# The prologue of a conditioned transformer block: another order of loads, smaller weight parts, identity products

**Profile.** The page is one execution under the profiler, slowest core; times in us unless marked ns, Lnnn a source line. Parts: engine busy times, 40 slices in busy tenths (PEclk is TensorE's granted clock), DMA queues, the critical chain, the costliest instruction groups (busy, mean ns, idle before and its releaser), DMA issues.

```text
span 659.4 us, 20554 instructions
## 1 busy us (share of the span) xinstructions
PE 647.0 (98%) x8462; PEld 615.7 (93%) x8462; DVE 458.4 (70%) x896; ACT 309.7 (47%) x553; POOL 244.3 (37%) x325
## 2 busy tenths in 40 slices
PE   5999999999999999999999999999999999999997
PEld 5889999999999999999999999999999999999797
DVE  5685957849487593957849486684957759496775
ACT  3575626436363444616435362544626345462542
POOL 1224334333442534334334432533344344433431
PEclk9999999999999999999999999999999999999999
DMA  8544142432414234151433414234241433424101
GB/s 271 167 129 127 50 113 80 143 95 95 111 64 124 83 127 111 67 137 35 143 95 108 101 69 129 71 132 106 95 112 53 126 91 126 97 74 131 50 2 49
DMA packets 98850, 67.46 MB, mean 102 GB/s; under 512 B 55056, under 2 KB 93392, under 8 KB 98832
## 3 DMA queue, kind: packets, MB, share of 16 engines
q1 hardware_dynamic: 98832, 67.21, 34.8%
HBM read 44.25 MB, written 22.94 MB: 102 GB/s over the span
## 4 chain that ended last, share of the span: by engine, by line
PE 94%; DVE 2%; ACT 1%; DMA 1%; POOL 1%; SPq 1%; issue 0%; DVEq 0%; POOLq 0%
PE dense L387 81%; PE scores L387 5%; PE att L387 4%; PE probs_t_ps L387 2%; PE dense L429 2%; DMA qk<-in_L_cond_W_mod_dram 1%; PE probs_t_ps L472 0%; DVE probs L870 0%; ACT probs_t L716 0%; DVE h_lo L937 0%; DVE row_max L865 0%; ACT gelu L708 0%; SPq L318 0%; POOL x L1245 0%; POOL o_buf L1243 0%
## 5 line engine op out<-in xcount | busy, mean ns | idle before, releaser
L387 PE MATMUL dense<-h_hi,wqkv_hi 128*128 128x256 f32 x512 | 148.7, 290 | 0.0
L387 PE MATMUL dense<-h_hi,wqkv_lo 128*128 128x256 f32 x512 | 145.2, 284 | 0.0
L387 PE MATMUL dense<-h_lo,wqkv_hi 128*128 128x256 f32 x512 | 145.2, 284 | 0.0
L673 ACT ACTIVATE qk<-dense 128x512 f32<-128x512 f32 x128 | 75.7, 592 | 122.0 <-PE dense L387 119.0
L387 PEld LDWEIGHTS dense<-h_hi,wqkv_hi 128*128 128x128 f32 x512 | 98.5, 192 | 2.0 <-issue 0.8
L387 PEld LDWEIGHTS dense<-h_lo,wqkv_hi 128*128 128x128 f32 x512 | 98.6, 192 | 0.0
L387 PEld LDWEIGHTS dense<-h_hi,wqkv_lo 128*128 128x128 f32 x512 | 98.4, 192 | 0.0
L1229 POOL TENSOR_TENSOR probs<-probs,row_inv 128x512 f32<-128x512 f32 x64 | 74.9, 1189 | 59.0 <-DVE row_inv L878 59.0
L387 PE MATMUL dense<-w_hi,g_hi 128*128 128x256 f32 x256 | 74.0, 289 | 0.0
L387 PE MATMUL dense<-h_hi,w_hi 128*128 128x256 f32 x256 | 72.8, 284 | 0.3 <-DVE h_lo L937 0.2
L387 PE MATMUL dense<-wout_hi,att_hi 128*128 128x256 f32 x256 | 72.6, 284 | 0.0
(11 more groups left out here) (116 smaller groups left out, 1612.3 us busy)
## 6 DMA issues: line engine op xcount, KB each, us to landing
probs_t<-turned_rows SPq DMA_DIRECT2D x112, 128.0 KB, 2.8
gate<-gate_rows SPq DMA_DIRECT2D x64, 128.0 KB, 3.1
turned_rows<-xn SPq DMA_DIRECT2D x14, 512.0 KB, 2.6
turned_rows<-probs SPq DMA_DIRECT2D x14, 512.0 KB, 2.7
x_ln<-in_x_dram SPq DMA_DIRECT2D x18, 256.0 KB, 3.0
x_res<-in_x_dram SPq DMA_DIRECT2D x16, 256.0 KB, 2.7
features<-x_ln SPq DMA_DIRECT2D x60, 64.0 KB, 1.8
h<-features SPq DMA_DIRECT2D x60, 64.0 KB, 2.5
```

The costliest lines, as they stand in the source:

```text
L387: return nc.tensor.matmul(ps, a, b, start=start, stop=stop)
L673: nc.scalar.activation(dst, src, ACT.Copy).then_inc(made, 1)
```

**Starting point.**

| what | value |
|---|---|
| time, median of 3 runs | 661.88 us (661.82 to 661.93) |
| time of the profiled execution | 661.22 us |
| span of the profiled execution | 659.4 us |
| TensorE (PE) busy | 647.0 us, 98% |
| VectorE (DVE) busy | 458.4 us, 70% |
| ACT busy | 309.7 us, 47% |
| GpSimd (POOL) busy | 244.3 us, 37% |
| share of PE in the chain that ended last | 94% |
| granted TensorE clock, mean | 1.00 |

**Reference program.**

```python
mod = silu(c) @ W_mod + b_mod                  # c: 64 x 256, one row for each batch
sh_msa, sc_msa, g_msa, sh_mlp, sc_mlp, g_mlp = split(mod, 6)
x = x + g_msa * attention(layernorm(x) * (1 + sc_msa) + sh_msa)     # W_qkv, W_out, b_out; 16 heads of 64
x = x + g_mlp * ff(layernorm(x) * (1 + sc_mlp) + sh_mlp)            # gelu(x @ W1 + b1) @ W2 + b2, 1024 wide
# x: 64 batches x 64 tokens x 256 features, float32
```

**Modification.** The loads are put in another order: x's first rows follow the condition, then both biases as rows (20 rows of 128 values, which TensorE transposes and VectorE copies), then the first modulation's weights in two halves, and w_qkv in six column parts instead of four; the second step's x stands ahead of the gates' weights. VectorE adds the shift of the first step, which GpSimd did. TensorE multiplies the identity by itself eight times in three places, with results that nothing reads. The transpose of the second step's rows moves ahead of the gates' product.

```diff
+        bias_cols = sb("bias_cols", [P, 6 * DC + MC])
+        bmod_col, b1_col = bias_cols[:, 0:6 * DC], bias_cols[:, 6 * DC:]
+        bias_rows = gate1[0:6 * DC + MC, 0, 0:P]
...
-        Q_PARTS, K_PARTS, V_PARTS = 2, 3, 4
+        COLUMNS = [(0, DIM, stage_q), (DIM, HALF, stage_q), (HALF, INNER, stage_q),
+                   (INNER, INNER + HALF, stage_k), (INNER + HALF, 2 * INNER, stage_k), (2 * INNER, 3 * INNER, stage_v)]
...
+        Q_PARTS, K_PARTS, V_PARTS = 3, 5, 6
...
             sp.dma_start(c_in, cond).then_inc(cond_in, 16)
-            sp.dma_start(wmod1, wmod_v[:, :, 0, 0:2, :].rearrange("p c s n -> p c (s n)")).then_inc(wmod1_in, 16)
...
             load_x(0, Turn(1, 0))
-            sp.dma_start(bmod_col[:, :], b_mod.rearrange("(m p) -> p m", p=P),
-                         allow_slow_non_contiguous=True).then_inc(bmod_in, 16)
+            sp.dma_start(bias_rows[0:6 * DC, :], b_mod.rearrange("(m p) -> m p", p=P)).then_inc(bias_in, 16)
+            sp.dma_start(bias_rows[6 * DC:, :], b1.rearrange("(m p) -> m p", p=P)).then_inc(bias_in, 16)
+            for half, section in enumerate((SC1, SH1)):
+                sp.dma_start(wmod1[:, :, section * DIM:(section + 1) * DIM], wmod_v[:, :, 0, section, :]).then_inc(wmod1_in[half], 16)
...
-            sp.dma_start(stage_q, wqkv_v[:, :, 0:INNER]).then_inc(stage_in[0], 16)
+            load_columns(0)
+            load_columns(1)
             sp.dma_start(wmod2, wmod_v[:, :, 1, 0:2, :].rearrange("p c s n -> p c (s n)")).then_inc(wmod2_in, 16)
-            sp.dma_start(stage_k, wqkv_v[:, :, INNER:2 * INNER]).then_inc(stage_in[1], 16)
+            for i in range(2, K_PARTS):
+                load_columns(i)
+            load_x(1, Turn(2, 1))
...
-            sp.dma_start(stage_v, wqkv_v[:, :, 2 * INNER:]).then_inc(stage_in[2], 16)
-            load_x(1, Turn(2, 1))
+            load_columns(K_PARTS)
...
-            sp.dma_start(b1_col[:, :], b1.rearrange("(m p) -> p m", p=P),
-                         allow_slow_non_contiguous=True).then_inc(consts_in, 16)
+            sp.wait_ge(w_hi_made, Q_PARTS)
...
+            def keep_busy(n):
+
+                for _ in range(n):
+                    pe_mm(dense[2][:, 0, 0:P], ident[:, :], ident[:, :], True, True)
+
             pe.wait_ge(filled, 4)
+            keep_busy(3)
             pe.wait_ge(cond_in, 16)
...
+            keep_busy(4)
+            pe.wait_ge(bias_in, 32)
+            n = 6 * DC + MC
+            nc.tensor.transpose(s_ps[1][:, 0:n], bias_rows, ident[0:n, 0:n]).then_inc(mod_ps, 1)
...
+            pe.wait_ge(wmod1_in[0], 16)
+            modulation(av_ps[0], wmod1, range(DC, 2 * DC))
+            pe.wait_ge(wmod1_in[1], 16)
+            modulation(av_ps[1], wmod1, range(DC))
...
             rows1_transposed(first, EARLY_BANK["ln1t0"])
+            keep_busy(1)
             pe.wait_ge(wmod2_in, 16)
-            modulation(pt_ps, wmod2)
-            for u in range(4):
-                if u % 2 == 0:
-                    split(1 + u // 2)
+            modulation(pt_ps, wmod2, range(2 * DC))
+            for u in range(6):
+                split((1, 2, 3, 3, 4, 4)[u])
                 project_qk(u, first, EARLY_BANK)
+            rows1_transposed(Turn(2, 1), EARLY_BANK["ln1t1"])
...
-            for u in range(4, 8):
-                if u == 6:
-                    rows1_transposed(Turn(2, 1), EARLY_BANK["ln1t1"])
+            for u in range(6, 8):
...
-            dve.wait_ge(mod_made, 2)
             scale1(0, first)
+            dve.wait_ge(mod_made, 2)
+            dve.wait_ge(scaled1, 1)
+            hv = h1[:, :, :].rearrange("p c (b k) -> p c b k", b=NB)
+            nc.vector.tensor_tensor(hv, hv, mod_t[:, SH1, :, 0:NB].unsqueeze(3).to_broadcast([P, DC, NB, SEQ]), ALU.add).then_inc(h1_made, 1)
             split_low(0)
...
             ln1_root(first)
+            ln1_root(Turn(2, 1))
             pool.wait_ge(mod_made, 2)
-            shift1(0, first)
-            ln1_root(Turn(2, 1))
```

More of the change, by code:

```diff
@@ L142, in dit_block_kernel @@
         b2_bc = sb("b2_bc", [P, DIM])
-        b1_col = sb("b1_col", [P, MC])
         mod_t = sb("mod_t", [P, 4, DC, BATCH])
         ident = sb("ident", [P, P])
-        bmod_col = sb("bmod_col", [P, 6 * DC])
+        bias_cols = sb("bias_cols", [P, 6 * DC + MC])
+        bmod_col, b1_col = bias_cols[:, 0:6 * DC], bias_cols[:, 6 * DC:]
         minus_half = sb("minus_half", [P, TILES])
@@ L192, in att_bank @@
             return s_ps[b] if t == 1 and in_loop(this) else av_ps[b]
-        cond_in, bmod_in, wmod1_in, wmod2_in, gates_w_in, consts_in = sem("cond_in"), sem("gates_w_in"), sem("bmod_in"), sem("wmod1_in"), sem("wmod2_in"), sem("consts_in")
-        stage_in, small_in, w_hi_made, w_lo_made = sems("stage_in", 3), sems("small_in", 3), sem("w_hi_made"), sem("w_lo_made")
+        cond_in, bias_in, wmod2_in, gates_w_in, consts_in = (sem(n) for n in ("cond_in", "bias_in", "wmod2_in", "gates_w_in", "consts_in"))
+        wmod1_in = sems("wmod1_in", 2)
+        stage_in, w_hi_made, w_lo_made = sems("stage_in", 6), sem("w_hi_made"), sem("w_lo_made")
         filled = sem("filled")
-        c_exp_made, silu_step, c_t_done = sem("c_exp_made"), sem("silu_step"), sem("c_t_done")
-        silu_t_made, mod_ps, mod_made, gates_made = sem("silu_t_made"), sem("mod_ps"), sem("mod_made"), sem("gates_made")
+        c_exp_made, silu_step = sem("c_exp_made"), sem("silu_step")
+        mod_ps, mod_made = sem("mod_ps"), sem("mod_made")
         x_in, xres_in, gate1_in, gate2_in, stored = (sem(n) for n in ("x_in", "xres_in", "gate1_in", "gate2_in", "stored"))
@@ L227, in dit_block_kernel @@
         gates_v = gate_rows.rearrange("(s t b) g d -> s b g t d", t=TILES, b=2)
[L231 to L234, removed]
-        Q_PARTS, K_PARTS, V_PARTS = 2, 3, 4
+        COLUMNS = [(0, DIM, stage_q), (DIM, HALF, stage_q), (HALF, INNER, stage_q),
+                   (INNER, INNER + HALF, stage_k), (INNER + HALF, 2 * INNER, stage_k), (2 * INNER, 3 * INNER, stage_v)]
+        PARTS = [(wqkv_hi[:, :, m:n], wqkv_lo[:, :, m:n], stage[:, :, m % INNER:(n - 1) % INNER + 1], stage_in[i], 16)
+                 for i, (m, n, stage) in enumerate(COLUMNS)]
+        Q_PARTS, K_PARTS, V_PARTS = 3, 5, 6
         by_rows = [(w, src, slice(i, i + 2), slice(0, DIM)) for w, src in (((wout_hi, wout_lo), w_out),) for i in range(0, PAIRS, 2)]
@@ L242, in dit_block_kernel @@
             stage = small_stages[i % 3].rearrange("p (c n) -> p c n", c=chunks.stop - chunks.start)
-            PARTS.append((hi[:, chunks, cols], lo[:, chunks, cols], stage, small_in[i % 3], 16 * (i // 3 + 1)))
+            PARTS.append((hi[:, chunks, cols], lo[:, chunks, cols], stage, stage_in[i % 3], 16 * (i // 3 + 2)))
             small_sources.append(src.rearrange("(c p) n -> p c n", p=P)[:, chunks, cols])
@@ L311, in load_small, with load_columns @@
                     sp.wait_ge(w_lo_made, V_PARTS + i - 2)
-                sp.dma_start(PARTS[V_PARTS + i][2], small_sources[i]).then_inc(small_in[i % 3], 16)
+                sp.dma_start(PARTS[V_PARTS + i][2], small_sources[i]).then_inc(stage_in[i % 3], 16)
             load_x(0, Turn(1, 0))
-            sp.dma_start(bmod_col[:, :], b_mod.rearrange("(m p) -> p m", p=P),
-                         allow_slow_non_contiguous=True).then_inc(bmod_in, 16)
+            sp.dma_start(bias_rows[0:6 * DC, :], b_mod.rearrange("(m p) -> m p", p=P)).then_inc(bias_in, 16)
+            sp.dma_start(bias_rows[6 * DC:, :], b1.rearrange("(m p) -> m p", p=P)).then_inc(bias_in, 16)
+            for half, section in enumerate((SC1, SH1)):
+                sp.dma_start(wmod1[:, :, section * DIM:(section + 1) * DIM], wmod_v[:, :, 0, section, :]).then_inc(wmod1_in[half], 16)
             wqkv_v = w_qkv.rearrange("(c p) n -> p c n", p=P)
-            sp.dma_start(stage_q, wqkv_v[:, :, 0:INNER]).then_inc(stage_in[0], 16)
+            def load_columns(i):
+                m, n, _ = COLUMNS[i]
+                sp.dma_start(PARTS[i][2], wqkv_v[:, :, m:n]).then_inc(PARTS[i][3], 16)
+            load_columns(0)
+            load_columns(1)
             sp.dma_start(wmod2, wmod_v[:, :, 1, 0:2, :].rearrange("p c s n -> p c (s n)")).then_inc(wmod2_in, 16)
-            sp.dma_start(stage_k, wqkv_v[:, :, INNER:2 * INNER]).then_inc(stage_in[1], 16)
+            for i in range(2, K_PARTS):
+                load_columns(i)
+            load_x(1, Turn(2, 1))
             for g in range(2):
@@ L323, in _ @@
             sp.dma_start(gate_bias, b_mod.rearrange("(g s n) -> g s n", g=2, s=3)[:, 2, :].partition_broadcast(BATCH)).then_inc(gates_w_in, 16)
-            sp.dma_start(stage_v, wqkv_v[:, :, 2 * INNER:]).then_inc(stage_in[2], 16)
-            load_x(1, Turn(2, 1))
+            load_columns(K_PARTS)
             sp.dma_start(bout_bc[:, :], b_out.partition_broadcast(P)).then_inc(consts_in, 16)
             sp.dma_start(b2_bc[:, :], b2.partition_broadcast(P)).then_inc(consts_in, 16)
```

(77 more changed lines are left out.)

**Forecast.** TensorE was taken to set the time. First projection 3.6 us earlier plus 0.9 us of half-rate products gave 4.5 us, less 0.3 us for VectorE and ACT: 657.7 us, between 656.0 and 660.3.

**After the run.** Run time stayed within half a per cent, down by 0.14%.

The changed kernel takes 660.85 us (median of 22 runs, 660.08 to 662.09), the kernel before 661.90 (661.02 to 662.85) beside it. The ratio is 0.9986, with a 95% interval of 0.9979 to 0.9992: faster by 0.14%, about 0.9 us, where 4.2 us were forecast.

A forecast was written before the change was run, and what follows sets the result against it.

The forecast's parts named there:

- 12.4 was forecast: End of the prologue: the first projection starts at 12.4 us instead of 15.99, 3.6 us earlier.
- That TensorE bounds the kernel, so that what the prologue saves moves the end: Whole kernel: TensorE is busy 98% of the span, so prologue savings move the end if the first step keeps it fed.
- The 0.3 us that the forecast took off for more work on VectorE and ACT behind the earlier start: Behind the earlier start: extra work on VectorE and ACT may return 0.3 us of the win.
- The identity products raise the rate early, so that the modulations take 2 to 2.5 us: Prologue on TensorE: if identity products raise the rate early, both modulations take about 2 to 2.5 us instead of 3.65.
- the case that the rate rises no earlier: Prologue on TensorE: the first projection starts near 13.8 us and only 2.2 us is won; no chance given.
- No projection goes at half rate any more, which gives back 0.9 us: First 48 projection products: they took 6.65 us against 5.74 at 0.12 us each; about 0.9 us is given back.
- The second modulation's weights land near 9 us: Prologue loads: with some 0.5 MB less and no four-byte pieces ahead, these weights land near 9 us.
- The first modulation starts near 5.7 us: Prologue on TensorE: the first modulation still starts near 5.7 us, where it started at 5.96 before.

**Why the prediction was wrong.**

**The main cause.** In the profiled execution TensorE's rate stayed at half until 16.7 us, behind both modulations. These took 3.65 and 3.31 us, against 3.65 and 3.67 before, TensorE became the limit itself, and the first projection started at 14.6 us where 12.4 was forecast. With the identity products replaced by more and wider products of fp32r, which put the rise at 7.0 us, both modulations took 1.90 us, and the kernel took 658.96 us against 662.19, a ratio of 0.9954 (0.9940 to 0.9968) instead of 0.9986 (0.9979 to 0.9992): by the ratios 3.0 us below the kernel before instead of 0.9. Of these 2.1 us the two profiles show 1.1, an earlier first projection (14.30 us) and shorter projections, as the changed kernel's profile is of its shortest execution, 0.8 us below the median. Even with the early rise the win stays 1.2 us short of the 4.2 us that were forecast. So half rate is the larger part of the miss; whether it is more than that isn't shown, as the added products also put other steps off.

**That TensorE bounds the kernel, so that what the prologue saves moves the end: right.** From the first scores to the end it is 627.2 us before and 627.3 after. The 0.3 us that the forecast took off for more work on VectorE and ACT behind the earlier start rested on no measured row, and no more than 0.1 us of it shows there.

**The identity products raise the rate early, so that the modulations take 2 to 2.5 us: the step that failed.** The prediction put the start at 12.4 us on this, and kept 13.8 us for the case that the rate rises no earlier. In the profiled execution of the changed kernel the rate rose at 16.7 us, 2.1 us behind the first projection, as it had risen at 17.8 us before, 1.8 us behind it. The modulations, busy as TensorE was from 6.4 to 14.6 us with only them, transposes and one identity product, did not raise it. Without the identity products the kernel took 661.19 us against 662.19 (ratio 0.9990, 0.9981 to 0.9999), which can't be told from the change.

In 6 of the changed kernel's 22 executions the mean granted clock is 0.992, in the other 16 and in all 11 without identity products 1.000. In a profiled execution with a mean of 0.995, of a kernel with more identity products, the missing part is 6.8 us at half rate behind an early rise. By that measure 0.992 stands for an estimated 10 us. So in these six the identity products seem to have raised the rate, and it fell again; none of them was profiled. They took 660.63 to 661.33 us, no less than the rest: even where the step may have happened, it won nothing.

It isn't that such products can't do it: in a kernel that held TensorE at them up to 7 us, they raised the rate at 6.6 us. Those of the change end at 5.65 us, and behind the bias transpose a gap of 0.5 us follows. But the gap alone is not the reason: with fp32r products in their place that left no gap, TensorE was busy without a break from 1.46 us in the profiled execution, and the rate rose only at 17.5 us. What makes the rate rise early in one execution and not in another stays open.

The Trainium skill, TensorE: Matmul & The Clock Gate, section Part 1: The HAM clock gate, says that "the default state is throttled, and activity releases the throttle", and that the same kernel reaches the full rate after a different number of products in different runs. The traces agree that the rate is low at first and rises later: products of 256 columns start 0.21 us apart and then 0.12 us. One trace shows that activity alone isn't always enough: the 16 us of unbroken work at half rate just named. On the second point, with identity products up to 6.5 us five of twelve executions took 658.5 to 658.7 us, the others 660.0 to 661.9. That the five are those with an early rise is argued from the size of the step; none of the five was profiled.

**No projection goes at half rate any more, which gives back 0.9 us: wrong, for the same reason.** The first 72 projection products took 9.67 us, 1.0 us more than at 0.12 us each. With the rise at 7.0 us they took 8.87.

**The second modulation's weights land near 9 us: the mechanism was right, the size was not.** They landed at 10.5 us in the profiled execution, where 12.28 had been the time before, and TensorE's wait of 1.2 us for them is gone. This is what the change won: with these weights put behind another 512 KB, TensorE waited 2.23 us for them and the kernel took 662.63 us against 662.19 (ratio 1.0005, 0.9996 to 1.0014). The landing isn't steady: the same order of loads gave 10.5 us in the changed kernel's profile, its shortest execution, and 11.1 to 12.4 us in five profiles of its variants. TensorE asked for these weights at 11.1 us, so in longer executions of the changed kernel it may have waited for them after all; that is not shown.

**The first modulation starts near 5.7 us: mis-sized, and no row was given for it.** It started at 6.38, 0.42 us later than before, and not behind the bias, as the trace names it (VectorE's last step there is no condition of it), but by all signs behind its weights: their first half was issued at 2.85 us, behind x and the biases, and took about 3.4 us to land. In the kernel without identity products the trace names the load of these weights outright, and the first modulation starts at 6.56 us.

The sum by the traces, changed kernel against the one before, up to the first projection: start of the first modulation +0.42, wait for the rows -0.41, transposes -0.24, identity product +0.43, wait for the second weights -1.21, second modulation -0.36, together -1.4 us. The start that the prediction gave for a rate that rises no earlier, 13.8 us with 2.2 us won, was missed by 0.8 us: the first modulation came 0.7 us later than it said, the identity product, for which it had no term, stood in TensorE's series with 0.43 us, and the second modulation was 0.3 us shorter, if 3.65 us, the time of before, are put for it. Behind the first projection 0.2 us more are lost up to the first scores (16.42 us instead of 16.26), as a little more of the projections goes at half rate.

**What stays open.** How near to 12.4 us the first projection can come. In no profiled execution did it start before 14.30 us. In the two in which the first modulation took 1.90 us, the low rows came last in one, held up by the added products, and the second modulation's weights in the other. No profile shows short modulations without either delay.

**What to carry to other kernels.**

When a prologue is to start sooner, add up the engine's own series at the rate that the trace shows there, and not at the rate of the loop; filling products count for nothing in the sum until a trace shows the step in the spacing of the products behind them. A load moved ahead wins at most the wait that ended on it, here 1.2 us, as far as the next branch allows. And products that keep an engine busy must not stand ahead of something that others wait for: ahead of one small transpose, they cost VectorE's branch 1.3 us.

**What the runs showed of the hardware.**

- Of the eight kernels profiled, six had TensorE's rate at half for the first 16.7 to 22.1 us, although TensorE was busy most of the time from 6.6 us on; in two it rose at 6.6 and 7.0 us.
- The granted clock in the windows reads 1.00 over stretches in which products start 0.21 us apart, up to the first change that was recorded; where a fall was recorded, the same spacing goes with 0.50. At the start of a trace the spacing of equal products is the safer reading.
- Unbroken work doesn't always raise the rate soon: with fp32r products in place of the identity products and no gap, TensorE was busy from 1.46 us on, and the products came closer only at 17.5 us.
- The rate can fall again within the prologue: at 13.4 us, behind 2.0 us of idle time in two waits, in the kernel with identity products up to 7 us; the 72 projections then took 10.87 us instead of 8.87. The Trainium skill, TensorE: Matmul & The Clock Gate, section HAM oscillation, tells of waits for loads that bring the rate down again. This trace agrees in that the rate fell behind waits, but these were shorter than those told of there: 0.83 us for rows from VectorE and 1.20 us for a load.
- Executions of one kernel differ by up to 3.5 us: with identity products up to 7 us, from 658.5 to 662.0, and the longest is the one whose early rise was lost again. The changed kernel's 22 lie within 2.0 us, those without identity products within 2.5.
